# Routing of a mixture-of-experts stage: one-hots in another layout, a token product on another engine, and another order of two steps

## The chip, the cores and the metric

The kernel runs on one core of one Trainium2 chip. The metric is the device time of one execution in microseconds (us), smaller is better. Engines are named as the profile names them: PE (TensorE matmul) and PEld (its weight load), DVE (VectorE), ACT (ScalarE), POOL (GpSimd), SP (SyncE, here only an issuer of DMAs); a "q" behind a name is its sequencer or queue.

## What is computed

Input x is 2 x 1024 rows of 256 numbers. Four stages follow each other, each reading the layer norm of x and adding to x:

```python
x = x + L0_xattn(layernorm(x), ctx)                 # cross attention, 16 heads, 64 keys, relative bias
x = x + L0_ffn(layernorm(x))                        # 8 experts, the best 2 of each row
x = x + L1_xattn(layernorm(x), ctx, ctx, bias)      # cross attention with a bias of 2x16x1024x64
x = x + L1_ffn(layernorm(x))                        # self attention, 4 of 16 heads chosen per batch

def L0_ffn(x, gate_w, w1, b1, w2, b2):
    probs = softmax(x_flat @ gate_w.T)
    topk_probs, topk_idx = top_k(probs, 2)
    hidden = relu(einsum('th,ehf->tef', x_flat, w1) + b1)
    all_out = einsum('tef,efh->teh', hidden, w2) + b2
    y = sum(take_along_axis(all_out, topk_idx) * topk_probs)
```

The change lies in the second stage, between the gate's logits and the first expert's first matmul.

## The kernel before

Every engine has a program of its own, written out by hand in its order; semaphores join them. The 2048 rows are 16 tiles (NT) of 128 rows (P), one row to a partition. The expert stage doesn't compute all experts for all rows. It sorts the 4096 pairs (row, expert) into 39 blocks (NBLK) of 128 pairs, each block of a single expert, and runs the blocks one after the other.

**Routing**, all of it between the last logits and the first block. DVE finds the two best experts of each row (`two_best`, L996 to L1012), PE counts the pairs per tile and expert with two matmuls (L1405, L1406), DVE turns the counts into a place for each pair (L1022 to L1037) and splits the place into a block number and an offset in it (L1038 to L1040, tile `part`, f16). Then the sorted list must be inverted: for block j and offset o, which row stands there? It is done with one-hots and matmuls:

- DVE compares the 32 block numbers of a partition (2 choices x 16 tiles) with 0 to 38: `in_block`, 128 x 32 x 39 in f16, one instruction (L1045).
- ACT multiplies `in_block` with the row numbers (`token`), 16 instructions (L653 to L657).
- DVE compares the 32 offsets with 0 to 127: `at_offset`, 128 x 32 x 128 in f16, two instructions (L1051). It lies in the memory of `hid`; DVE waits ahead of it until the DMAs that read `hid` have landed (L1048).
- DVE sums the exponentials and makes the two weights of each row (L1055 to L1058).
- PE runs dummy matmuls (`keep_awake(44)`, L1407), transposes the weights (L1409), and then does 48 matmuls with `at_offset[:, n, :]` as the stationary and `in_block[:, n, :]` as the moving operand (L1414, 32 of them, and L1416, 16). The first sum, over all n, is the row number of each block and offset.
- DVE turns it into `row_i` (L1062), and then compares the ends of the experts' blocks with 0 to 38 to get the expert of each block (`ends`, L1063 to L1066, in the memory of `hid`), and the addresses for the results (L1069 to L1072).

Comparands are `iota16` (0 to 127 once, f16, step one), broadcast over n; the block numbers and offsets are broadcast along the innermost dimension. In both one-hots n is the slow dimension and the number the fast one.

**Behind the routing** each block is a gather by POOL of 128 rows (`tokens`, L516, waits for `r_rows_set` at L510), a transposition by PE (`c_xT`, L1425), a copy by ACT (L666), 32 matmul passes with the expert's first weights (L1438; ACT and DVE have copied them to `kblk[0]`, L304, after `r_expert_set`), a relu shared by ACT and DVE, 16 passes with the second weights (L1454), a sum and a product on DVE and a scatter-add by POOL (L530). ACT copies the transposed row weights (L659), SP writes them to memory (L365), and POOL reads them back per block (L521) after its first two gathers.

POOL is idle from its last inverse deviation (L502, `some_rstd(0, 2, ...)`) until `row_i`. `kblk[0]` holds keys of the first attention until its last scores, and then nothing until the first expert's weights. PE, between the transposed weights' matmuls and the first block, runs `keep_awake(16)` (L1457).

Of the kernel before, what the change touches and what calls it, by code (L numbers as in the profile page):

```python
# [18 lines left out]
F16 = mybir.dt.float16  # L19
F32R = mybir.dt.float32r  # L20
U32 = mybir.dt.uint32
ALU = mybir.AluOpType
# [3 lines left out]
P = 128  # L26
# [3 lines left out]
NT = B * S // P  # L30
# [9 lines left out]
E, F, TOPK = 8, 1024, 2  # L40
FC = F // P
NBLK = (B * S * TOPK + E * (P - 1)) // P
# [23 lines left out]
def build(nc, a, out):  # L66
    with ExitStack() as ctx:
        def sb(name, shape, dt=F32):
            return ctx.enter_context(nc.sbuf_tensor(name, shape, dt))
# [23 lines left out]
        hT = sb("hT", [P, 2, KC, P])  # L93

        hid = sb("hid", [P, 2, F])
# [15 lines left out]
        weight = sb("weight", [P, TOPK, NT])  # L111
# [4 lines left out]
        iota16 = sb("iota16", [P, P], F16)  # L116
        token = sb("token", [P, NT])
# [5 lines left out]
        row_i = sb("row_i", [P, NBLK], I32)  # L123
# [5 lines left out]
        in_block = sb("in_block", [P, TOPK * NT, NBLK], F16)  # L129
        at_offset = hid[:, :, :].rearrange("p a n -> p (a n)").bitcast(F16).rearrange("p (c n) -> p c n", n=P)  # L130
# [14 lines left out]
        def shaped(space, at, shape):  # L145
# [36 lines left out]
        kblk_flat = [v[:, :, :, :].rearrange("p c b n -> p (c b n)") for v in kblk]  # L182
# [5 lines left out]
        ctxT2 = [v[:, KC * P:(1 + B) * KC * P].rearrange("p (b c n) -> p b c n", b=B, c=KC) for v in ctxTs]  # L188
        w1_now = kblk[0][:, :, :, :].rearrange("p c b n -> p c (b n)")
# [3 lines left out]
        psS = ps("psS", [P, 2, H * M])  # L193
        psP = ps("psP", [P, H * M])
# [60 lines left out]
            tables_set h_out0 h_out1 h_out2 h_out3 r_logit_ps  # L255
# [11 lines left out]
        G = {n: sem(n) for n in names}  # L267
        per_layer = """kv_ps kv_set s_rel
            hT_ps hT q_ps q s_ps s_bias s_max s_sub p pT_ps pT o_ps xb p_half p_quarter p_sum p_rsum scale scaleT_ps scaleT oT y_ps x""".split()
        L = {n: sem("a_" + n) for n in per_layer}  # L270
# [135 lines left out]
        def _(pool):  # L406
# [19 lines left out]
            pool.iota(token[:, :], [[P, NT]], base=1, channel_multiplier=1, allow_small_or_imprecise_dtypes=True)  # L426
# [8 lines left out]
                               base=0, pattern=[[-1, B], [0, P]], channel_multiplier=1)  # L435
# [70 lines left out]


# [78 lines left out]
        def _(act):  # L586
# [66 lines left out]
            act.wait_ge(G["r_one_hot_set"], 1)  # L653
            for t in range(NT):
                slabs = in_block[:, :, :].rearrange("p (k t) n -> p k t n", k=TOPK)[:, :, t, :]
                last = act.mul(slabs, slabs, token[:, t:t + 1])
            last.then_inc(G["r_in_block_set"], 1)  # L657
# [131 lines left out]
        def _(dve):  # L789
# [244 lines left out]
            for k in range(TOPK):  # L1034
# [10 lines left out]
            dve.tensor_tensor(in_block[:, :, :], blocks.unsqueeze(2).to_broadcast([P, TOPK * NT, NBLK]),  # L1045
                              iota16[:, 0:NBLK].unsqueeze(1).to_broadcast([P, TOPK * NT, NBLK]), ALU.is_equal).then_inc(G["r_one_hot_set"], 1)
            for i in range(HN):
                dve.wait_ge(G[f"h_out{i}"], 16 * NG // HN)  # L1048
            for k in range(TOPK):
                n = slice(k * NT, (k + 1) * NT)  # L1050
                dve.tensor_tensor(at_offset[:, n, :], offset[:, n].unsqueeze(2).to_broadcast([P, NT, P]),  # L1051
                                  iota16[:, :].unsqueeze(1).to_broadcast([P, NT, P]), ALU.is_equal).then_inc(G["r_at_offset_set"], 1)

            ends = hid[:, 0, 0:NBLK * E].rearrange("p (j e) -> p j e", e=E)
# [5 lines left out]
            dve.wait_ge(G["r_rows_ps"], 1)  # L1060
            token_no = psS[:, 1, 0:NBLK]
            dve.tensor_scalar(row_i[:, :], token_no, 1.0, 0.0, ALU.subtract, ALU.max).then_inc(G["r_rows_set"], 1)  # L1062
# [3 lines left out]
            dve.tensor_scalar(expert_i[:, :], expert_f[:, :], float(E - 1), None, ALU.min).then_inc(G["r_expert_set"], 1)  # L1066
            dve.wait_ge(G["r_expert_set"], 1)
# [167 lines left out]
        def _(pe):  # L1235
            def transpose(dst, src):
                n = src.shape[0]
                return pe.transpose(dst, src, ident[0:n, 0:n])  # L1238

            def keep_awake(n):  # L1240

                for _ in range(n):
                    pe.matmul(psP[:, 512:512 + P], ident[:, :], ident[:, :], start=True, stop=True)
# [163 lines left out]
            keep_awake(44)  # L1407
            pe.wait_ge(G["r_weight"], 1)
            transpose(psP[0:TOPK * NT, 0:P], weight[:, :, :].rearrange("p k t -> p (k t)")).then_inc(G["r_weightT_ps"], 1)  # L1409
            pe.wait_ge(G["r_in_block_set"], 1)  # L1410
            for n in range(TOPK * NT):
                if n % NT == 0:
                    pe.wait_ge(G["r_at_offset_set"], n // NT + 1)
                pe.matmul(psS[:, 1, 0:NBLK], at_offset[:, n, :], in_block[:, n, :], start=n == 0, stop=n == TOPK * NT - 1)  # L1414
            for n in range(NT, TOPK * NT):
                last = pe.matmul(psS[:, 1, NBLK:2 * NBLK], at_offset[:, n, :], in_block[:, n, :], start=n == NT, stop=n == TOPK * NT - 1)  # L1416
            last.then_inc(G["r_rows_ps"], 1)

# [266 lines left out]
```

## Time and profile before

| | us |
|---|---|
| median of 3 runs (lowest, highest) | 823.17 (821.09, 824.29) |
| the profiled execution: its time | 823.57 |
| its span, first to last instruction | 821.8 |
| PE busy in the span | 764.2 (93%) |
| DVE / ACT / POOL busy | 460.7 / 356.7 / 296.1 |
| mean granted clock of PE | 0.985 of full |

The profile is of one execution. Its time is 1.8 us longer than its span (start and end of the program), and 0.4 us above the median. Busy times are sums over stages that are bound by different things. Start times below are us from the start of the span; the routing lies between about 120 and 141 us of it. A matmul on f32 operands is recorded as two passes, so `keep_awake(44)` is 88 records.

### The profile page before, as it was taken

Reading aid. Unit: us, or ns where it says so; the run is one execution under the profiler, and the core shown is the slowest. Engines: PE = TensorE matmul, PEld = TensorE weight load, DVE = VectorE, ACT = ScalarE, POOL = GpSimd, SP = SyncE. Lnnn points to the kernel's source line nnn. Section 1 sums busy time; section 2 is a strip of 40 time slices with the busy share of each in tenths; the row PEclk is TensorE's granted clock in tenths of the full one; section 3 lists DMA queues with packets and bytes.
Section 4 is the critical chain, followed back from the end, with each engine's and each line's share of the span. In section 5 each row is a group of like instructions: output and inputs, shape, how many; then the busy total and the mean of one; then the engine's idle time right before and its main releaser. Section 6 shows DMA issues by size and latency. Waiting matters only on the chain.

```text
span 821.8 us, 17910 instructions
## 1 busy us (share of the span) xinstructions
PE 764.2 (93%) x6035; PEld 627.4 (76%) x6036; DVE 460.7 (56%) x1074; ACT 356.7 (43%) x724; POOL 296.1 (36%) x307
## 2 busy tenths in 40 slices
PE   7999888999999999999998999778999999999986
PEld 5677678899999999999886777545667776777765
DVE  4888976333333333333326899852556566555563
ACT  2666633333333333333312666542355555555552
POOL 2444412355555555555524888511000101001010
PEclk9999989999999999999999999979999999999999
DMA  8990084122212222212219577100000000000000
GB/s 243 389 340 2 6 263 164 27 39 38 33 32 38 38 38 38 32 33 38 38 20 211 114 199 177 22 2 1 1 7 8 14 6 14 7 8 13 6 14 14
DMA packets 74993, 56.02 MB, mean 68 GB/s; under 512 B 45712, under 2 KB 69856, under 8 KB 74816
## 3 DMA queue, kind: packets, MB, share of 16 engines
q1 hardware_dynamic: 66080, 45.06, 18.8%
q0 software_dynamic: 8736, 10.25, 8.0%
q8 instruction: 30, 0.49, 0.3%
q14 instruction: 19, 0.16, 0.1%
q10 hardware_dynamic: 128, 0.06, 0.0%
HBM read 43.79 MB, written 11.57 MB: 67 GB/s over the span
## 4 chain that ended last, share of the span: by engine, by line
PE 79%; DVE 10%; ACT 3%; issue 3%; POOL 2%; DMA 2%; DVEq 0%; ACTq 0%; POOLq 0%
PE psS L1438 16%; PE psB L1454 16%; PE psP L1238 10%; PE psB L1587 8%; PE psS L1558 7%; PE psB L1336 3%; PE psS L1328 3%; PE psA L1313 2%; ACT experts L760 2%; PE psA L1238 2%; PE psA L1602 2%; PE psS L1504 2%; PE psB L1238 2%; DVE experts L905 1%; DMA hn<-d_h,row_i 1%
## 5 line engine op out<-in xcount | busy, mean ns | idle before, releaser
L1438 PE MATMUL psS<-hT,kblk 128*128 128x128 f32 x1248 | 145.9, 275 | 1.3 <-issue 0.9
L1438 PEld LDWEIGHTS psS<-hT,kblk 128*128 128x128 f32 x1248 | 142.5, 192 | 1.8 <-issue 1.1
L1454 PE MATMUL psB<-experts,hid 128*128 x624 | 141.2, 380 | 0.8 <-DVE y_sb L1085 0.8
L1454 PEld LDWEIGHTS psB<-experts,hid 128*128 128x128 f32 x624 | 115.7, 190 | 15.2 <-issue 1.2
L1238 PEld LDWEIGHTS psP<-ident,experts 128*128 128x128 f32 x768 | 84.3, 141 | 34.1 <-issue 27.5
L1238 PE MATMUL psP<-ident,experts 128*128 128x128 f32 x768 | 102.6, 277 | 6.0 <-ACT experts L613 3.2
L530 POOL DMA_INDIRECT d_x<-y_sb,carry x39 | 63.2, 1620 | 120.4 <-DVE y_sb L1089 120.4
L304 ACT COPY kblk<-experts 128x1024 f32 x39 | 40.8, 1046 | 124.6 <-PE psS L1438 121.1
L574 POOL TENSOR_TENSOR experts<-experts 128x256 f32<-128x256 f32 x16 | 9.8, 612 | 228.3 <-DVE experts L1194 228.3
L304 DVE COPY kblk<-experts 128x1024 f32 x39 | 27.5, 704 | 109.6 <-PE psS L1438 108.7
L1179 DVE TENSOR_REDUCE experts<-psS 128x1 f32<-128x1024 f32 x64 | 78.0, 1220 | 10.0 <-PE psS L1558 10.0
L1188 DVE COPY experts<-psP 128x1024 f32<-128x1024 f32 x32 | 39.2, 1224 | 77.8 <-PE psP L1238 77.8
L752 ACT ACTIVATE experts<-psS,experts 128x1024 f32<-128x1024 f32 x64 | 76.7, 1207 | 7.1 <-DVE experts L1181 7.0
L760 ACT COPY experts<-psP 128x1024 f32<-128x1024 f32 x32 | 32.4, 1012 | 108.2 <-PE psP L1238 108.2
L1558 PE MATMUL psS<-experts 64*128 64x512 f32 x256 | 63.6, 615 | 0.0
L516 POOL DMA_INDIRECT hn<-d_h,row_i x39 | 47.9, 1228 | 38.5 <-DVE row_i L1062 26.0
L1085 DVE TENSOR_TENSOR y_sb<-psB,b_all 128x256 f32<-128x256 f32 x39 | 16.6, 424 | 61.2 <-PE psB L1454 61.2
L1100 DVE TENSOR_SCALAR hid<-psS,b1T 128x128 f32<-128x128 f32 x156 | 43.9, 344 | 10.6 <-issue 7.5
L682 ACT ACTIVATE hid<-psS,b1T 128x128 f32<-128x128 f32 x156 | 44.2, 365 | 5.0 <-PE psS L1438 5.0
L521 POOL DMA_INDIRECT expert_f<-d_w,carry x39 | 38.0, 973 | 11.9 <-issue 11.9
L666 ACT COPY hT<-psA 128x256 f32<-128x256 f32 x39 | 14.5, 373 | 61.0 <-PE psA L1238 61.0
L617 ACT COPY experts<-psP 128x1024 f32<-128x1024 f32 x32 | 32.4, 1013 | 18.3 <-PE psP L1238 18.3
(227 smaller groups left out, 1231.2 us busy)
## 6 DMA issues: line engine op xcount, KB each, us to landing
experts<-L_ffn_w SPq DMA_DIRECT2D x16, 1024.0 KB, 12.8
experts<-fside_Bx16xSxS SPq DMA_DIRECT2D x16, 512.0 KB, 4.4
d_h<-hid SPq DMA_DIRECT2D x8, 256.0 KB, 3.8
d_x<-X SPq DMA_DIRECT2D x8, 256.0 KB, 4.0
out<-X SPq DMA_DIRECT2D x16, 128.0 KB, 1.7
X<-x SPq DMA_DIRECT2D x1, 1536.0 KB, 9.6
X<-d_x SPq DMA_DIRECT2D x1, 1536.0 KB, 9.7
wqo<-laid_wqo SPq DMA_DIRECT2D x2, 512.0 KB, 5.7
```

The lines of the kernel that those rows point to most:

```text
L304: copy(w1_now[:, c, :], experts[:, bass.ds(e, 1), c * F:(c + 1) * F].rearrange("p o n -> p (o n)")).then_inc(done, 1)
L516: pool.indirect_dma_start(out=hn[:, j % 2, :], out_offset=None, in_=d_h, in_offset=bass.IndirectOffsetOnAxis(ap=row_i[:, j:j + 1], axis=0))\
L530: pool.indirect_dma_start(out=d_x, out_offset=bass.IndirectOffsetOnAxis(ap=add_to_i[:, j:j + 1], axis=0), in_=y_sb[:, j % 2, :], in_offset ...
L682: last = act.activation(hid_T[:, r % 2, f, :], psS[:, r % 2, f * P:(f + 1) * P], ACT.Relu, bias=b1T[:, bass.ds(e * FC + f, 1)])
L752: act.activation(probs_e[:, k % 2, :], psS[:, k % 2, :], ACT.Exp, bias=mx_e[:, k % 2, 1:2], scale=score_scale[:, r // TB, 0, k:k + 1], acc ...
L760: act.copy(probsT_e[:, 1], psP[:, :].rearrange("p (c n) -> p c n", c=TB)).then_inc(G["e_pT_act"], 1)
L1179: dve.tensor_reduce(mx_e[:, k % 2, 0:1], psS[:, k % 2, :], AX, ALU.max).then_inc(G["e_mx"], 1)
L1238: return pe.transpose(dst, src, ident[0:n, 0:n])
L1438: last = pe.matmul(psS[:, r % 2, f * P:(f + 1) * P], w1_now[:, c, f * P:(f + 1) * P], hT[:, r % 2, c, :], start=c == 0, stop=c == KC - 1)
L1454: last = pe.matmul(psB[:, 0:D], hid_T[:, r % 2, f, :], experts[:, bass.ds(e, 1), o:o + D].rearrange("p o n -> p (o n)"), start=f == 0, sto ...
L1558: last = pe.matmul(psS[:, u, n * 512:(n + 1) * 512], q_e[p0:p0 + RD, r % 2, j, :], keys_e[p0:p0 + RD, r // TB, j, n * 512:(n + 1) * 512], ...
L1587: last = pe.matmul(psB[p0:p0 + RD, j * P:(j + 1) * P], vals[r // TB][:, c, k * RD:(k + 1) * RD], probsT_e[:, k % 2, c, :], start=c == 0, s ...
```

## The change

The diff, without the declarations of names:

```diff
-        token = sb("token", [P, NT])
+        token16 = sb("token16", [P, TOPK * NT], F16)
-        in_block = sb("in_block", [P, TOPK * NT, NBLK], F16)
-        at_offset = hid[...].bitcast(F16).rearrange("p (c n) -> p c n", n=P)
+        in_block = sb("in_block", [P, NBLK, TOPK * NT], F16)
+        at_offset = hid[...].bitcast(F16).rearrange("p (o c) -> p o c", o=P)
+        number16 = kblk_flat[0].bitcast(F16).rearrange("p (o c) -> p o c", o=P)
 # POOL, at the start
-            pool.iota(token[:, :], [[P, NT]], base=1, channel_multiplier=1, ...)
+            pool.iota(token16[:, :].rearrange("p (k t) -> p k t", k=TOPK), [[0, TOPK], [P, NT]], base=1, channel_multiplier=1, ...)
 # POOL, behind some_rstd(0, 2, NT - 2, NT)
+            pool.wait_ge(L["s_ps"], NT)
+            pool.iota(number16[:, :, :], [[1, P], [0, TOPK * NT]], base=0, channel_multiplier=0, ...).then_inc(G["number16_set"], 1)
 # ACT
-            act.wait_ge(G["r_one_hot_set"], 1)
-            for t in range(NT):
-                slabs = in_block[:, :, :].rearrange("p (k t) n -> p k t n", k=TOPK)[:, :, t, :]
-                last = act.mul(slabs, slabs, token[:, t:t + 1])
-            last.then_inc(G["r_in_block_set"], 1)
 # DVE
-            dve.tensor_tensor(in_block[:, :, :], blocks.unsqueeze(2).to_broadcast([P, TOPK * NT, NBLK]),
-                              iota16[:, 0:NBLK].unsqueeze(1).to_broadcast([P, TOPK * NT, NBLK]), ALU.is_equal).then_inc(G["r_one_hot_set"], 1)
+            dve.wait_ge(G["number16_set"], 1)
+            dve.tensor_tensor(in_block[:, :, :], blocks.unsqueeze(1).to_broadcast([P, NBLK, TOPK * NT]),
+                              number16[:, 0:NBLK, :], ALU.is_equal).then_inc(G["r_one_hot_set"], 1)
+            dve.wait_ge(G["r_one_hot_set"], 1)
+            dve.tensor_tensor(in_block[:, :, :], in_block[:, :, :], token16[:, :].unsqueeze(1).to_broadcast([P, NBLK, TOPK * NT]),
+                              ALU.mult).then_inc(G["r_in_block_set"], 1)
             ...
             for k in range(TOPK):
                 n = slice(k * NT, (k + 1) * NT)
-                dve.tensor_tensor(at_offset[:, n, :], offset[:, n].unsqueeze(2).to_broadcast([P, NT, P]),
-                                  iota16[:, :].unsqueeze(1).to_broadcast([P, NT, P]), ALU.is_equal).then_inc(G["r_at_offset_set"], 1)
-            ends = hid[:, 0, 0:NBLK * E].rearrange("p (j e) -> p j e", e=E)
+                dve.tensor_tensor(at_offset[:, :, n], offset[:, n].unsqueeze(1).to_broadcast([P, P, NT]),
+                                  number16[:, :, n], ALU.is_equal).then_inc(G["r_at_offset_set"], 1)
             # the weights of the rows, as before (L1055 to L1058)
-            dve.wait_ge(G["r_rows_ps"], 1)
-            token_no = psS[:, 1, 0:NBLK]
-            dve.tensor_scalar(row_i[:, :], token_no, 1.0, 0.0, ALU.subtract, ALU.max).then_inc(G["r_rows_set"], 1)
+            ends = hT[...].rearrange("p (j e) -> p j e", e=E)
             # ends, expert_f, expert_i, as before (L1063 to L1066)
+            dve.wait_ge(G["r_rows_ps"], 1)
+            token_no = psS[:, 1, 0:NBLK]
+            dve.tensor_scalar(row_i[:, :], token_no, 1.0, 0.0, ALU.subtract, ALU.max).then_inc(G["r_rows_set"], 1)
 # PE
-            keep_awake(44)
-            pe.wait_ge(G["r_weight"], 1)
-            transpose(psP[0:TOPK * NT, 0:P], weight[:, :, :].rearrange("p k t -> p (k t)")).then_inc(G["r_weightT_ps"], 1)
+            keep_awake(32)
             pe.wait_ge(G["r_in_block_set"], 1)
             for n in range(TOPK * NT):
                 if n % NT == 0:
                     pe.wait_ge(G["r_at_offset_set"], n // NT + 1)
-                pe.matmul(psS[:, 1, 0:NBLK], at_offset[:, n, :], in_block[:, n, :], start=n == 0, stop=n == TOPK * NT - 1)
+                pe.matmul(psS[:, 1, 0:NBLK], at_offset[:, :, n], in_block[:, :, n], start=n == 0, stop=n == TOPK * NT - 1)
             # the second sum, n from NT on, with the same change of indices
             last.then_inc(G["r_rows_ps"], 1)
+            pe.wait_ge(G["r_weight"], 1)
+            transpose(psP[0:TOPK * NT, 0:P], weight[:, :, :].rearrange("p k t -> p (k t)")).then_inc(G["r_weightT_ps"], 1)
```

In words: both one-hots now have n as the fast dimension (32 columns of 2 bytes, or 16 of them at a time) and the number as the slow one. The comparand is a table of 128 x 32 numbers written by POOL. Every operand of the four DVE instructions steps by one element in its innermost dimension. A column of a matmul operand now lies 32 elements (64 bytes) from the next. The product with the row numbers is one DVE instruction instead of 16 on ACT. PE does the 48 row matmuls ahead of the transposition of the weights, with 12 dummy matmuls fewer ahead of them; DVE finds the experts of the blocks ahead of `row_i`.

## Rows read from the trace of the kernel before

**Rows 1.** The page: the chain that ended last, share of the span by engine
```profile
PE 79%; DVE 10%; ACT 3%; issue 3%; POOL 2%; DMA 2%; DVEq 0%; ACTq 0%; POOLq 0%
```

**Rows 2.** Chain of waits, 118 to 152 us: start, length (us), what
```profile
130.34 4.49 DVE hid L1051 x2
...
135.95 0.81 PE psS L1414 x32
136.76 0.42 PE psS L1416 x16
...
137.20 0.21 DVE row_i L1062
...
137.47 0.87 issue
138.34 3.05 DMA hn<-d_h,row_i
...
142.40 3.84 PE psS L1438 x32
```

**Rows 3.** Timeline, 116 to 152 us: start, length (us), engine, line, instruction, count
```profile
123.82 11.32 PE L1243 MATMUL psP<-ident 128*128 128x128 f32 x88
...
128.96 1.46 DVE L1045 TENSOR_TENSOR in_block<-part,iota 128x1248 f16<-128x1248 f16 x1
130.34 4.49 DVE L1051 TENSOR_TENSOR hid<-part,iota 128x2048 f16<-128x2048 f16 x2
130.46 4.12 ACT L656 ACTIVATE in_block<-in_block,token 128x78 f16<-128x78 f16 x16 [6.14 <-DVE in_block L1045]
134.75 0.36 DVE L991 TENSOR_REDUCE small<-logit 128x16 f32<-128x128 f32 x1
...
135.43 0.18 DVE L1058 TENSOR_TENSOR weight<-weight,small 128x16 f32<-128x16 f32 x1
...
137.01 3.82 PE L1243 MATMUL psP<-ident 128*128 128x128 f32 x32
...
137.31 0.47 DVE L1063 TENSOR_TENSOR hid<-nblk,iota 128x312 f32<-128x312 f32 x1
...
138.34 0.22 DVE L1066 TENSOR_SCALAR expert_i<-expert_f 128x39 int32<-128x39 f32 x1
...
140.20 0.69 DVE L304 COPY kblk<-experts 128x1024 f32 x1 [0.91 <-issue]
```

**Rows 4.** Groups by form, 120 to 142 us: busy us, mean ns | idle before
```profile
L1051 DVE TENSOR_TENSOR hid<-part,iota 128x2048 f16<-128x2048 f16 x2 | 4.5, 2282 | 0.0
...
L1045 DVE TENSOR_TENSOR in_block<-part,iota 128x1248 f16<-128x1248 f16 x1 | 1.5, 1457 | 0.0
...
L304 DVE COPY kblk<-experts 128x1024 f32 x1 | 0.7, 694 | 0.9 <-issue 0.9
...
L1035 DVE TENSOR_TENSOR rc<-hot,rb 128x128 f32<-128x128 f32 x2 | 0.6, 292 | 0.1
```

**Rows 5.** Timeline of POOL, 0 to 14 us
```profile
2.54 0.24 POOL L424 IOTA iota<- 128x128 f32 x1
...
3.01 0.14 POOL L427 IOTA spare_row<- 128x1 f32 x1
```

**Rows 6.** Timeline of POOL, 90 to 128 us (nothing of POOL behind this row)
```profile
111.37 0.96 POOL L502 TENSOR_TENSOR inv_std<-var_eps,minus_half 128x2 f32<-128x2 f32 x1 [5.28 <-DVE var_eps L854]
```

**Rows 7.** Windows: length, busy (count) PE, PEld, DVE, ACT, POOL; PE clock, DMA share, GB/s
```profile
131.00:133.00 2.00, 2.00 (x21) 2.00 (x20) 2.00 (x2) 2.00 (x10) 0.00 (x0) 1.00 0.08 28
...
147.00:149.00 2.00, 1.12 (x8) 0.92 (x9) 1.22 (x5) 1.85 (x5) 1.46 (x2) 1.00 0.10 20
```

**Rows 8.** Timeline in the expert loop, 375 to 405 us
```profile
376.66 1.31 POOL L516 DMA_INDIRECT hn<-d_h,row_i  x1 [0.30 <-issue]
...
377.16 0.69 DVE L304 COPY kblk<-experts 128x1024 f32 x1 [2.71 <-PE psS L1438]
...
391.15 0.99 POOL L516 DMA_INDIRECT hn<-d_h,row_i  x1 [0.30 <-issue]
```

More of the change, by code:

```diff
@@ L128, in build @@
         weightT = ra[0:TOPK * NT, :, :].rearrange("p e t -> p (e t)")
-        in_block = sb("in_block", [P, TOPK * NT, NBLK], F16)
-        at_offset = hid[:, :, :].rearrange("p a n -> p (a n)").bitcast(F16).rearrange("p (c n) -> p c n", n=P)
+        in_block = sb("in_block", [P, NBLK, TOPK * NT], F16)
+        at_offset = hid[:, :, :].rearrange("p a n -> p (a n)").bitcast(F16).rearrange("p (o c) -> p o c", o=P)
         hn_g = hid[:, :, :].rearrange("p a (b i d) -> p (a b) i d", b=2, i=2)
@@ L254, in build @@
             y_added r_weight r_weightT_ps r_weightT weights_kept r_to_set
-            tables_set h_out0 h_out1 h_out2 h_out3 r_logit_ps
+            tables_set number16_set h_out0 h_out1 h_out2 h_out3 r_logit_ps
             r_less r_exp r_hot16 r_rank_ps r_rows_ps r_rows_set r_expert_set r_in_block_set r_one_hot_set r_parts_set r_at_offset_set
@@ L425, in _ @@
             pool.iota(iota16[:, :], [[1, P]], base=0, channel_multiplier=0, allow_small_or_imprecise_dtypes=True)
-            pool.iota(token[:, :], [[P, NT]], base=1, channel_multiplier=1, allow_small_or_imprecise_dtypes=True)
+            pool.iota(token16[:, :].rearrange("p (k t) -> p k t", k=TOPK), [[0, TOPK], [P, NT]], base=1, channel_multiplier=1,
+                      allow_small_or_imprecise_dtypes=True)
             pool.iota(spare_row[:, :], [[1, 1]], base=B * S + 1, channel_multiplier=1, allow_small_or_imprecise_dtypes=True)
@@ L505, in _ @@
             some_rstd(0, 2, NT - 2, NT)
+            pool.wait_ge(L["s_ps"], NT)
+            pool.iota(number16[:, :, :], [[1, P], [0, TOPK * NT]], base=0, channel_multiplier=0,
+                      allow_small_or_imprecise_dtypes=True).then_inc(G["number16_set"], 1)
             for i in range(HN):
@@ L1058, in _ @@
             dve.tensor_tensor(weight[:, 1, :], weight[:, 0, :], small[:, 3, :], ALU.mult).then_inc(G["r_weight"], 1)
-            dve.wait_ge(G["r_rows_ps"], 1)
-            token_no = psS[:, 1, 0:NBLK]
-            dve.tensor_scalar(row_i[:, :], token_no, 1.0, 0.0, ALU.subtract, ALU.max).then_inc(G["r_rows_set"], 1)
+            ends = hT[:, :, :, :].rearrange("p a c n -> p (a c n)")[:, 0:NBLK * E].rearrange("p (j e) -> p j e", e=E)
             link(dve.tensor_tensor(ends, nblk[:, 1, :].unsqueeze(1).to_broadcast([P, NBLK, E]),
@@ L1413, in _ @@
                     pe.wait_ge(G["r_at_offset_set"], n // NT + 1)
-                pe.matmul(psS[:, 1, 0:NBLK], at_offset[:, n, :], in_block[:, n, :], start=n == 0, stop=n == TOPK * NT - 1)
+                pe.matmul(psS[:, 1, 0:NBLK], at_offset[:, :, n], in_block[:, :, n], start=n == 0, stop=n == TOPK * NT - 1)
             for n in range(NT, TOPK * NT):
-                last = pe.matmul(psS[:, 1, NBLK:2 * NBLK], at_offset[:, n, :], in_block[:, n, :], start=n == NT, stop=n == TOPK * NT - 1)
+                last = pe.matmul(psS[:, 1, NBLK:2 * NBLK], at_offset[:, :, n], in_block[:, :, n], start=n == NT, stop=n == TOPK * NT - 1)
             last.then_inc(G["r_rows_ps"], 1)
+            pe.wait_ge(G["r_weight"], 1)
+            transpose(psP[0:TOPK * NT, 0:P], weight[:, :, :].rearrange("p k t -> p (k t)")).then_inc(G["r_weightT_ps"], 1)
             def c_xT(j, r):
```

## The prediction, made before the changed kernel was run

> **What bounds the kernel now.** I read the page's chain of waits first: the work that ended last is PE for 79% of the span and DVE for 10% [rows 1]. The change touches neither PE's large stages nor the loops, so the question is whether its stretch lies on the chain at all. The chain of 118 to 152 us says that it does: one-hots, row matmuls, `row_i`, gather, first expert matmuls follow each other with no other branch between [rows 2]. Behind 142.40 us PE goes through 39 blocks that wait for nothing else of the routing; a microsecond won before it is a microsecond won at the end. The timeline then shows the stretch instruction by instruction [rows 3]. The time that the change can alter is from the start of the one-hots, 128.96, to the start of `row_i`, 137.20: 8.24 us, 1% of the span. From `row_i` to the first matmul of block 0 pass another 5.2 us (0.9 until POOL issues, 3.05 gather, transposition and copy), which the change leaves as they are [rows 2].
>
> In these 8.24 us DVE is the bound until 135.61: `in_block` 1.46, both `at_offset` 4.49, the weights' three operations to 135.61. Then PE is: transposition and 48 matmuls, which start only behind it although their operands were there at 134.83, because the transposition stands in front and waits for the weights [rows 2, 3]. ACT's 16 products run beside `at_offset` and end at 134.58, before it: hidden.
>
> **The change part by part.**
>
> *DVE's price per element.* In the old form 1248 elements take 1457 ns and 2048 take 2282 [rows 4]: 825 ns for 800 elements, 1.03 ns each, and 170 ns fixed. The new form is in no row. Upper bound: the rate stays, 1457 and 2282. Lower bound: the fastest DVE rate of the trace, the copy of 1024 elements in 694 ns [rows 4], (694 - 170) / 1024 = 0.51 ns each; this gives 170 + 1248 x 0.51 = 0.81 us and 170 + 2048 x 0.51 = 1.22 us. I take the lower one. What the slow form has and the copy has not is an operand whose innermost step is zero (`part` broadcast), and this the change removes. Against it: `rc<-hot,rb`, two inputs with unit steps, takes 292 ns for 128 elements, (292 - 170) / 128 = 0.95 ns each, the slow rate; but in f32, while all new operands have two bytes. So unit steps alone don't do it, and the two bytes must.
>
> The Trainium skill ("VectorE: DVE Perf Modes", The perf-mode tier table) says that `tensor_tensor` doubles its rate with 16-bit operands of unit step, and stays single in f32; the trace agrees on its f32 half (292 ns), and no row here shows the other. By it the sum would be -2.0 us, as below; by the trace's two-input rate in f32 it would be +1.35 (the first rival).
>
> *DVE's sequence*, from 128.96. Compare 0.81, product 0.81 with a self-wait of 0.02 ahead: 130.60. An instruction that needn't wait starts some 0.07 before its predecessor's end (130.34 against 130.42) [rows 3]. Two `at_offset` of 1.22, two such overlaps: 132.9. Weights: from L991's start 134.75 to L1058's end 135.61, 0.86 us, started 0.08 early: 133.7. Experts of the blocks: from 137.31 to 138.56, 1.25 us [rows 3], again 0.08 early: 134.9, and `row_i` may start 0.1 before that last end, **134.85**. They stood behind `row_i` before and cost its path nothing; now they stand in front and cost 1.2.
>
> *PE's sequence.* `keep_awake(44)` ends at 135.14 [rows 3]. Twelve matmuls fewer are 24 records; two microseconds of it hold about 19 whole ones [rows 7] (its 21 counts the cut ones), so 0.107 each, 2.6 us: it ends near 132.5, and its successor can enter at 132.4. The 48 row matmuls go at (0.81 + 0.42) / 48 = 26 ns each [rows 2], the last lasting 0.18. The first 16 are through at 132.8, the other 32 wait for the second `at_offset` (132.9) and end at 133.9. This is before DVE asks (134.85). Now the price that no row shows: columns of both operands 64 bytes apart. Lower bound: 26 ns as now. Upper bound: the pace of the f32 passes, a full reload of 128 columns each, 3.82 / 32 = 119 ns [rows 3]. I take 26, from the row that it is nearest to: same type, same columns, same count. Slack: 132.4 + 48 s + 0.18 = 134.85 gives s = 47 ns; up to there the stride is free.
>
> The Trainium skill speaks against this edit ("SBUF — State Buffer", Specifications (TRN2)): SBUF gives full bandwidth only if at least two accesses in turn fall in the same 16 bytes; here every one falls in another. It gives no figure for PE, and no row has such an operand.
>
> *What costs nothing, and behind what.* The table: an iota of 128 elements takes 0.24, one of a single element 0.14 [rows 5], so 0.0008 per element, about 3.4 us for 4096. POOL is free at 112.3 and has nothing until `row_i` [rows 6]; even at four times the price it would be done before 128.96. Its wait for the last scores has long passed, and behind it in the queue are only the waits for `hid`'s DMAs and `row_i`. The iota of `token16` adds 16 elements, 13 ns, at 3 us. ACT's 4.12 us vanish, off the path. The transposition of the weights moves behind the rows: weights at 133.7, rows done 133.9, so ACT copies and SP writes them near 134.5, 1.7 earlier than now; POOL asks for them after its second gather. SP has nothing behind this write until the last block. ACT's copy of the first weights waits for `expert_i` (134.95 instead of 138.56): earlier still. `keep_awake(16)`, 3.82 [rows 3], is over at 138.1, ahead of the gather. The expert weights' DMAs are over: from 131 on the DMA engines are busy for 0.08 of the time [rows 7].
>
> *What gets nearer.* DVE's copy of the first weights starts 3.0 us behind the start of `row_i` (140.20) [rows 3], and 1.25 of them were the experts' operations: now 1.75 behind, at 136.6, to 137.3. Gather 0 is issued by POOL from 134.85 + 0.2 + 0.93 = 136.0 on, for 1.2 us: the two now overlap. In the loop a gather's issue beside this copy takes 1.31 us, one without it 0.99 [rows 8]: +0.32. Lower bound nothing (the first issue takes 1.24 now, without a copy beside it), upper bound the whole 0.69 of the copy. I take 0.35. The gather lands at 139.4.
>
> *The sum.* `row_i`: one-hots and product end at 132.9 instead of 134.83, -1.9; behind them weights and experts up to `row_i` take 1.95 instead of 0.8, +1.15; PE's transposition and matmuls (135.61 to 137.20) are no longer in front, -1.6: 137.20 to 134.85, -2.35. Collision at the gather +0.35. **-2.0 us.** Against the profiled execution 823.57 - 2.0 = 821.6; that execution lies 0.4 above the median, so 823.17 - 2.0 = **821.2**.
>
> **The rivals.**
>
> *DVE keeps its rate* (compare, product and `at_offset` at 1.03 ns). 128.96 + 1.46 + 0.02 + 1.46 = 131.9, two of 2.2 more: 136.3, weights and experts 1.95: `row_i` at 138.2, +1.0 us, +1.35 with the collision: 824.5. For it: the two-input f32 row; against it, the copy. Chance 0.08.
>
> *PE pays for the stride and becomes the bound, in part.* Between 47 and 96 ns per matmul `row_i` follows PE: at 70, 132.4 + 3.36 + 0.18 = 135.9, -1.3 us, -0.9 with the collision: 822.2. The trace has no strided operand for or against. Chance 0.27. The rule of the Trainium skill on 16 bytes ("SBUF — State Buffer", above) would make this case.
>
> *The other side: PE pays more.* Place: L1414 and L1416. From s with 132.4 + 48 s + 0.18 = 137.20, s = 96 ns (88 with the collision), the kernel is slower than before; at the f32 pace, 119 ns, `row_i` is at 138.3, **+1.1 us, +1.45 with the collision: 824.6**. For it the f16 loads, at 26 ns a matmul now, would have to fall to the pace of f32. Chance 0.12.
>
> *The change doesn't do what it says*: the table is late. It would need 16.6 us for 4096 elements, five times the price of the rows. 0.02.
>
> *The clock.* PE's granted clock is 1.00 from 131 on [rows 7]. The new order leaves PE waiting from 138.1 to 139.4, against 140.83 to 141.4 now; at 147:149 PE is busy for 1.12 of 2.00 us and keeps 1.00 [rows 7]. A drop to the lower level over the first block would double its 3.84 us [rows 2]: -2.0 + 3.8 = +1.8, 825.0. 0.04.
>
> **How the numbers follow.** Forecast 0.47 (821.2), the rivals 0.08, 0.27, 0.12, 0.02, 0.04: none of them leaves 821 to 825 by its own size. Measurement of this kernel can tell about 0.5%, 4.1 us, from no change. To each case comes the spread of the runs, 1.6 us to either side (821.09 to 824.29). The range: below, 821.2 - 0.35 (no collision) - 1.85 for the spread, 819.0; above, the slow rivals, 824.6. About 0.1 lies outside on each side. Faster by over 0.5% (below 819.1): the forecast plus a lucky 2 us, 0.10. Slower (above 827.3): the slow rivals plus 2.7 us, 0.04. Within: 0.86.
>
> **What the profile after would show.** Compare and product near 810 ns, `at_offset` near 1220 (right), or 1457 and 2282 (wrong: DVE's rate). The distance between the row matmuls: 26 ns, below 47 (free), or above (PE bounds). `row_i` waits for nothing of PE's if the forecast holds; an idle time in front of it, put down to L1416, is the second or third rival. Its start near 134.85 and block 0's first matmul near 140.4 (142.40 now). The iota at 112.3 for 3 to 4 us with DVE's operations beside it unchanged. Wrong altogether: a total that moves while `row_i` moves by another amount, which would say that something behind the first block gave or took time.

## The result, and the profile after

The changed kernel takes **827.44 us** (median of 7 runs, 826.23 to 832.09) against 823.21 (7 runs, 821.09 to 824.58): ratio 1.0056, 95% interval 1.0034 to 1.0077. It is 4.2 us slower, where 2.0 us less were forecast, in a range that ended at 824.6. The profiled execution took 826.23 us, and its span is 824.5.

The page's chain by engine, beside [rows 1]:

```profile
PE 73%; DVE 10%; POOL 6%; issue 4%; ACT 3%; DMA 2%; DVEq 0%; POOLq 0%; ACTq 0%
```

The timeline of the changed kernel, 110 to 150 us (lines L1247, L1416, L1418, L1070 are L1243, L1414, L1416, L1062 of before), beside [rows 3, 6]:

```profile
111.10 6.57 DVE L865 TENSOR_SCALAR hid<-X,moments,inv_std 128x256 f32<-128x256 f32 x8
111.23 0.96 POOL L504 TENSOR_TENSOR inv_std<-var_eps,minus_half 128x2 f32<-128x2 f32 x1 [5.28 <-DVE var_eps L854]
...
112.04 4.21 POOL L510 IOTA kblk<- 128x4096 f16 x1
...
116.45 1.11 PE L1242 MATMUL psS<-ident,hid 128*128 128x128 f32 x4 [3.02 <-DVE hid L865]
...
125.72 0.23 DVE L1001 COPY logit<-psA 128x64 f32<-128x64 f32 x1 [4.67 <-PE psA L1294]
...
129.43 9.16 PE L1247 MATMUL psP<-ident 128*128 128x128 f32 x64
...
134.57 0.81 DVE L1046 TENSOR_TENSOR in_block<-part,kblk 128x1248 f16<-128x1248 f16 x1
135.41 0.81 DVE L1049 TENSOR_TENSOR in_block<-in_block,token 128x1248 f16<-128x1248 f16 x1
136.14 2.35 DVE L1055 TENSOR_TENSOR hid<-part,kblk 128x2048 f16<-128x2048 f16 x2
...
141.91 0.20 DVE L1070 TENSOR_SCALAR row_i<-psS 128x39 int32<-128x39 f32 x1 [1.49 <-PE psS L1418]
```

The same places in the kernel before:

```profile
111.24 2.67 DVE L865 TENSOR_SCALAR hid<-X,moments,inv_std 128x256 f32<-128x256 f32 x8
...
113.42 0.63 PE L1238 MATMUL psS<-ident,hid 128*128 128x128 f32 x4
...
120.11 0.22 DVE L1001 COPY logit<-psA 128x64 f32<-128x64 f32 x1 [2.81 <-PE psA L1290]
```

The one-hots take what was forecast for them. But they start at 134.57 instead of 128.96, 5.6 us late, and the lines above say where that begins: the eight `group_normed` instructions (L865) that took 2.67 us before take 6.57. One of them stands still for as long as POOL's iota runs. The view of that line (min/median/max, in ns):

```profile
L865 DVE TENSOR_SCALAR hid<-X,moments,inv_std x32: 393/404/4317, 100.7 to 547.8; 128x256 f32<-128x256 f32 x32
...
  PE psS L1242: 5.9, 3
```

404 ns is the median, and 4317 is the one beside the iota (4.21 us from 112.04). PE waits 3.02 us for it. The trace of the kernel before already had this in small, far from the edit:

```profile
525.65 1.25 DVE L865 TENSOR_SCALAR hid<-X,moments,inv_std 128x256 f32<-128x256 f32 x2
525.70 0.73 POOL L473 TENSOR_TENSOR X<-X,projb 128x256 f32<-128x256 f32 x1
```

Of these two `group_normed` one takes 403 ns and the other 927, beside a POOL instruction of 0.73 us (`table_behind_norm` has the same pair, 1.25 beside 0.74 us). That POOL's instruction is the cause there was not tested. The windows of the same kernel (length, busy and count of PE, PEld, DVE, ACT, POOL, then PE's clock, DMA share, GB/s) show the second price:

```profile
112.00:116.00 4.00, 1.43 (x14) 1.33 (x13) 4.00 (x2) 0.59 (x1) 4.00 (x2) 1.00 0.87 232
116.00:120.00 4.00, 3.55 (x18) 3.56 (x18) 3.70 (x14) 0.59 (x1) 0.25 (x1) 0.51 0.87 306
120.00:122.00 2.00, 2.00 (x12) 2.00 (x11) 0.93 (x4) 0.59 (x1) 0.00 (x0) 0.50 0.54 155
```

PE was busy for 1.43 of the first 4 us, and in the windows from 116 on its granted clock is 0.51 and 0.50, the lower of its two levels (1.2 and 2.4 GHz), so the rest of the gate runs at half clock. The same stretch before the change (windows of the kernel before):

```profile
114.00:116.00 2.00, 2.00 (x22) 2.00 (x20) 1.73 (x8) 1.17 (x2) 0.00 (x0) 1.00 1.02 183
116.00:118.00 2.00, 2.00 (x13) 2.00 (x13) 1.16 (x5) 0.58 (x1) 0.00 (x0) 0.56 1.04 260
```

There the clock fell too, at 116 and with PE busy, but by then most of the gate was through. Whether PE's wait made the clock fall in the changed kernel is therefore not shown; what is shown is that the wait left more of the gate to be done after the fall. In numbers, from the start of the eight `group_normed`: PE's transposition that waited begins 5.35 us behind it (before 2.18), the gate's last result is copied 9.27 us after that (before 6.69), and the one-hots follow 8.85 us later in both. So of 5.75 us, 3.17 are the hold's and 2.58 the half clock's over more of the gate.

The chain of the changed kernel, beside [rows 2]:

```profile
129.64 8.96 PE psP L1247 x64
138.59 2.18 PE psS L1416 x32
140.78 1.11 PE psS L1418 x16
...
141.91 0.21 DVE row_i L1070
...
142.18 0.87 issue
143.05 3.08 DMA hn<-d_h,row_i
...
147.14 3.84 PE psS L1442 x32
```

`row_i` starts 7.34 us behind the one-hots, before 8.24. Two things of PE stand there now: `keep_awake(32)`, which ended at 138.6 because part of it ran at half clock, and the row matmuls at 2.18 / 32 = 68 ns each instead of 26. In all `row_i` is +5.6 - 0.9 = 4.7 us late, and block 0 starts at 147.14 instead of 142.40. In the two profiled executions 2.7 of the 4.7 us are left at the end. Of the missing 2.0, 1.4 are a chance of the kernel before's execution: its last group of 32 matmuls took 3.37 us at a granted clock of 0.57, against 1.99 us at 1.00 in the changed one's. The medians differ by 4.2.

### The profile page after: what moved, and what is told of

Its sections match the earlier page's. It is cut to its first block, busy times and chain, and to the rows that moved or that the text cites. A ratio compares the mean times of both kernels' runs of the same rounds, so it can differ in the third digit from the quotient of the medians.

```text
span 824.5 us, 17849 instructions
## 1 busy us (share of the span) xinstructions
PE 764.8 (93%) x6011; PEld 627.9 (76%) x6012; DVE 462.6 (56%) x1075; ACT 353.1 (43%) x708; POOL 300.3 (36%) x308
## 4 chain that ended last, share of the span: by engine, by line
PE 73%; DVE 10%; POOL 6%; issue 4%; ACT 3%; DMA 2%; DVEq 0%; POOLq 0%; ACTq 0%
PE psS L1442 16%; PE psB L1458 16%; PE psP L1242 9%; PE psB L1591 8%; PE psS L1562 7%; POOL experts L470 3%; ACT experts L760 2%; PE psP L1247 2%; POOL experts L457 2%; PE psS L1508 2%; PE psA L1606 2%; DVE experts L905 2%; PE psB L1340 2%; PE psA L1242 1%; PE psS L1332 1%
## 5 line engine op out<-in xcount | busy, mean ns | idle before, releaser
L760 ACT COPY experts<-psP 128x1024 f32<-128x1024 f32 x32 | 32.4, 1012 | 108.2 <-PE psP L1242 108.2
L443 POOL TENSOR_TENSOR lnst<-lnst,minus_half 128x1 f32<-128x1 f32 x32 | 17.7, 552 | 62.8 <-ACT experts L616 27.5
```

Source lines behind the costliest of these rows:

```text
L760: act.copy(probsT_e[:, 1], psP[:, :].rearrange("p (c n) -> p c n", c=TB)).then_inc(G["e_pT_act"], 1)
```

## The experiments

For every traced kernel two stretches are given: **A** runs from the start of the last eight `group_normed` to the start of the one-hots (before 128.96 - 111.24 = 17.7, changed 23.5), and **B** from there to the start of `row_i` (8.24 and 7.34).

| kernel | A, us | B, us | time, and before's in the same comparison, us | ratio (95%) |
|---|---|---|---|---|
| changed | 23.5 | 7.3 | 827.44, 823.21 | 1.0056 (1.0034 to 1.0077) |
| before_plus_table | 23.5 | 8.6 | 831.06, 825.05 | 1.0077 (1.0055 to 1.0099) |
| table_behind_norm | 16.8 | 7.8 | 822.06, 825.05 | 0.9965 (0.9945 to 0.9985) |
| table_at_start | 17.9 | 8.3 | 823.15, 825.05 | 0.9985 (0.9954 to 1.0015) |
| hold_awake | 20.7 | 7.2 | 823.26, 824.59 | 0.9990 (0.9968 to 1.0011) |
| order_alone | 16.0 | 8.3 | 823.15, 824.59 | 0.9989 (0.9964 to 1.0015) |
| pairs | 16.0 | 5.8 | 822.05, 824.59 | 0.9967 (0.9943 to 0.9991) |
| pairs_again | 16.8 | 5.7 | 822.74, 825.47 | 0.9964 (0.9945 to 0.9983) |
| pairs_two_sums | 16.0 | 4.9 | 821.09, 825.47 | 0.9943 (0.9923 to 0.9964) |
| gate_awake | 19.0 | 5.9 | 822.50, 825.47 | 0.9967 (0.9946 to 0.9987) |

A differs with PE's clock too, among kernels that have no table at 112 us. It is 16.0 in the three traces (`order_alone`, `pairs`, `pairs_two_sums`) where the clock stays up to the last gate matmul, 16.8 to 17.9 where it falls late in the gate, and 20 to 20.4 where it falls at 114 (`stride_moving`, `table_at_start_ka24`). `gate_awake`'s 19.0 holds its own dummy matmuls as well. Where only A differs in this way, the intervals decide and not one trace.

**The table alone.** On the kernel before:

```diff
             some_rstd(0, 2, NT - 2, NT)
+            pool.wait_ge(L["s_ps"], NT)
+            pool.iota(number16[:, :, :], [[1, P], [0, TOPK * NT]], ...)
```

The edit also makes ACT and DVE wait for the table (`number16_set`) ahead of the first weights' copies. That wait was long over when they came: the table was done at 117.5, and the copies begin at 146.

> The kernel before, and POOL writes the table of 128 x 32 numbers as in the changed kernel; nobody reads it. Theory A (while POOL runs the iota, DVE's group_normed stands still; PE then waits, its clock falls and the gate and the dummy matmuls run at half clock): L865 has one instruction of over 4 us, the one-hots start near 134.6 instead of 128.96, and the time is about 5.6 us above before, 828.8. Theory B (the table is harmless; the changed kernel lost its time in the row matmuls and the new order): one-hots at 128.96, time as before, 823.2.

Its timeline, 108 to 156 us:

```profile
112.33 6.57 DVE L869 TENSOR_SCALAR hid<-X,moments,inv_std 128x256 f32<-128x256 f32 x8
...
113.26 4.21 POOL L508 IOTA kblk<- 128x4096 f16 x1
...
117.67 1.12 PE L1243 MATMUL psS<-ident,hid 128*128 128x128 f32 x4 [3.02 <-DVE hid L869]
```

These are the same 6.57, 4.21 and 3.02 us, with 6.0 us more on the time and nothing that reads the table. Theory B is out: the iota alone costs the 4.2 us of the whole change or more. The two ratios stand in different comparisons and their intervals overlap; of the 1.8 us between them, stretch B (8.6 against 7.3) accounts for 1.3.

**The same iota, one wait later.**

```diff
             pool.wait_ge(L["s_ps"], NT)
+            pool.wait_ge(A["h"], NG)
             pool.iota(number16[:, :, :], ...)
```

> The changed kernel with POOL's iota held back until DVE has finished the last group_normed (about 113.9 us), so it runs beside two_best. Theory A1 (POOL holds only those DVE operations that run at two elements per cycle from one source, like group_normed): two_best(0) is not held, one-hots start near 129.0, row matmuls bound row_i at 72 ns each: 132.4 + 48 x 0.072 + 0.24 = 136.1, 1.1 us before 137.2, time about 822. Theory A2 (it holds any DVE operation): two_best(0) waits until 118.1 and ends near 121.5 instead of 117.3, the second half starts 1.4 us late, time about 823.5. Theory B: no change against the changed kernel, 827.4.

The timeline of this kernel, whole, and of DVE alone:

```profile
111.71 2.69 DVE L866 TENSOR_SCALAR hid<-X,moments,inv_std 128x256 f32<-128x256 f32 x8
...
114.54 4.17 POOL L511 IOTA kblk<- 128x4096 f16 x1 [1.74 <-DVE hid L866]
```
```profile
114.57 0.26 DVE L992 TENSOR_REDUCE small<-logit 128x8 f32<-128x64 f32 x1
114.86 0.23 DVE L1006 TENSOR_TENSOR ra<-logit,small 128x64 f32<-128x64 f32 x1
115.12 0.22 DVE L1007 SCALAR_TENSOR_TENSOR ra<-ra,iota 128x64 f32<-128x64 f32 x1
```

The iota takes as long, and DVE's reduction and two-input operations beside it keep their 0.22 to 0.26 us, as without it. So this is theory A1: what POOL's iota holds is not DVE as such but only some of its operations. Held was the f32 `tensor_scalar` with one tensor source (4317 ns against 404). One source alone doesn't decide it, for the `tensor_reduce` has one too, from SBUF to SBUF, and ran its 0.26 us beside the iota. One wait turns the ratio from 1.0056 to 0.9965, an interval of 1.2 to 4.5 us less than before. That the time comes out at the 822 that the theory had named is partly luck: it expected 1.1 us less than before, and measured are 3.0.

The Trainium skill ("SBUF — State Buffer", SBUF: two separate sides) has the rule: DVE and GpSimd share one pair of SBUF ports, whoever starts first keeps it for its whole instruction, and DVE wants it in its two-port modes; with two SBUF inputs only against a GpSimd operation that reads SBUF. The trace agrees as far as it goes (4317 ns against 404, and 0.23 us undisturbed beside an iota, which reads nothing). That the mode of the instruction is what decides stays the page's word, since no run here changes the mode alone, and the traces don't say which POOL instructions do it: POOL's 0.96 us `tensor_tensor` on 128x2 elements, beside the same eight `group_normed` in the kernel before, leaves them at 2.67 us.

**The table elsewhere, and smaller.** The table has 8 equal columns here, stands in the memory of `y_sb` and is written at the start; the compares broadcast it four times:

```diff
-            pool.iota(number16[:, :, :], [[1, P], [0, TOPK * NT]], ...)     # at 112 us
+            pool.iota(number16[:, :, :], [[1, P], [0, 8]], ...)             # at 4.6 us, behind tables_set
```

> The changed kernel with a table of 8 equal columns instead of 32, 2 KB in the memory of y_sb, written by POOL at 4.6 us when DVE has nothing; the one-hots read it four times over (compares in rows of 8). Theory A: nothing holds DVE at 112 us, one-hots at 129.0, compares still at 810 and 1220 ns, row_i near 136.1, time about 822, 1.1 below before. Theory B: 827.4 as the changed kernel. If rows of 8 cost DVE its double rate: 1457 and 2282 ns, row_i near 138.2.

The compares take 0.81 and 2.35 / 2 us, so rows of 8 keep the rate. Nothing is held (A is 17.9). B is 8.3, though: `keep_awake(32)` ended at 133.83, 5.0 us behind the one-hots, and 48 matmuls at 68 ns follow. The time is 1.9 us under before's, with an interval from 3.8 less to 1.2 more: it can be told neither from before nor from the 1.1 us less that were expected.

> The kernel with the table at the start and 64-byte strides, with keep_awake(24) instead of 32. There the row matmuls began when keep_awake(32) ended (133.83) though both operands were ready at 132.8, and then took 3.3 us. If the dummy matmuls stand in the way: the row matmuls begin up to 1.7 earlier, when the first at_offset is ready (2.8 us behind the start of the one-hots), and row_i comes 7.0 us behind that start or earlier instead of 8.27.

In its trace the row matmuls begin at 135.09, 2.9 us behind the one-hots (132.16), and B is 6.4 against 8.3: the eight dummy matmuls less were worth 1.85 us there. A was 20.4, with the clock down from 114, and the time 823.42. The row matmuls themselves, and PE's clock in two stretches of them:

```profile
135.09 2.36 PE L1417 MATMUL psS<-in_block,hid 128*128 128x39 f16 x32 [0.67 <-DVE hid L1055]
137.28 1.27 PE L1419 MATMUL psS<-in_block,hid 128*128 128x39 f16 x16
138.37 0.39 PE L1243 MATMUL psP<-ident,weight 128*32 128x128 f32 x1
...
135.10:137.30 2.20, 2.20 (x33) 2.20 (x34) 2.11 (x5) 0.00 (x0) 0.00 (x0) 1.00 0.03 7
137.75:138.50 0.75, 0.75 (x13) 0.75 (x12) 0.22 (x2) 0.00 (x0) 0.00 (x0) 0.50 0.00 0
```

The first 32 take 2.19 / 32 = 68 ns each at a clock of 1.00, and the last 16, which run for most of their time at 0.50, take 1.09 / 16 = 68 ns too, the same 1.09 us as at a clock of 1.00 in the changed kernel.

**What PE pays for the stride.** On the kernel before, one operand's layout at a time (`stride_stationary`: `at_offset`, `stride_moving`: `in_block`):

```diff
-        at_offset = hid[...].rearrange("p (c n) -> p c n", n=P)
+        at_offset = hid[...].rearrange("p (n c) -> p c n", n=P)
```

> The kernel before with only at_offset laid out as in the changed kernel (columns of the stationary operand 64 bytes apart; in_block as before). If the stationary operand's stride makes the 72 ns per row matmul of the changed kernel: 72 ns here. If the moving operand's does: 26 ns. DVE's writes of at_offset, 64 bytes apart each, may take longer than 2282 ns.

> The kernel before with only in_block laid out as in the changed kernel (39 columns of the moving operand 64 bytes apart, stationary operand contiguous). The stationary operand's stride alone made 61 ns per row matmul (at half clock), both together 68. If the moving operand's stride is hidden behind the load: 26 to 30 ns here; if it costs by itself: 40 to 70. DVE and ACT write 2 of every 64 bytes: L1045 about 1248 x 4.4 = 5.5 us if their price is as for at_offset (9.0 us for 2048).

The timeline of the first, then of the second:

```profile
130.45 18.00 DVE L1051 TENSOR_TENSOR hid<-part,iota 128x2048 f16<-128x2048 f16 x2
...
149.22 2.15 PE L1414 MATMUL psS<-in_block,hid 128*128 128x39 f16 x32
151.20 1.17 PE L1416 MATMUL psS<-in_block,hid 128*128 128x39 f16 x16
```
```profile
131.55 5.67 DVE L1045 TENSOR_TENSOR in_block<-part,iota 128x1248 f16<-128x1248 f16 x1
...
143.07 2.36 PE L1414 MATMUL psS<-in_block,hid 128*128 128x39 f16 x32 [0.31 <-ACT in_block L656]
145.26 1.28 PE L1416 MATMUL psS<-in_block,hid 128*128 128x39 f16 x16
```

From the start of the 32 to that of the 16: 1.98 / 32 = 62 ns with the stationary operand's stride, 2.19 / 32 = 68 ns with the moving one's. PE was at its lower clock in both stretches (0.50), in the changed kernel at 1.00, but `table_at_start_ka24` has both strides at either clock, and 68 ns at both. So at 0.50 it is 62, 68 and, with both, 68: the two overlap, and the slower one counts. How much of the 62 the half clock alone would take stays open, since near columns ran at 0.50 in no run. The expectation of 26 to 30 for a hidden stride fell. Each of the two kernels was run once. Beside it: DVE writing single 2-byte elements 64 bytes apart takes 9.0 us for 2048 (2.28 before) and 5.67 for 1248 (1.46 before).

**Pairs.** What DVE needs is a unit step, what PE needs is near columns. Both have it if only two choices of n lie side by side:

```diff
-        in_block = sb("in_block", [P, NBLK, TOPK * NT], F16)
-        at_offset = hid[...].rearrange("p (o c) -> p o c", o=P)
+        in_block = sb("in_block", [P, NT, NBLK, 2], F16)
+        at_offset = hid[...].rearrange("p (g o c) -> p g o c", o=P, c=2)
-                pe.matmul(..., at_offset[:, :, n], in_block[:, :, n], ...)
+                pe.matmul(..., at_offset[:, n // 2, :, n % 2], in_block[:, n // 2, :, n % 2], ...)
```

The table is 128 x 2 numbers in this layout, written at 4.6 us into `y_sb`.

> Table, one-hots and product in pairs: both one-hots lie as [pair of n][number][2], so each instruction's innermost run is 2 elements of unit step and PE's columns lie 4 bytes apart instead of 64; the table is 128 x 2, written by POOL at 4.6 us. If only unit steps and two bytes make DVE's rate: 810 and 1220 ns as in the changed kernel; if short runs cost: more, at worst 1457 and 2282. If the 64 bytes made the 68 ns per row matmul: 26 to 35 ns here. Then rows are done at 132.9 (end of keep_awake(32), as measured with the table at the start: 133.8) + 48 x 0.026 + 0.2 = 134.3 to 135.3, row_i at 134.9 to 135.3, 2 us before 137.2: 821.2, the time that was forecast for the change.

Timeline:

```profile
125.57 0.81 DVE L1045 TENSOR_TENSOR in_block<-part,y_sb 128x1248 f16<-128x1248 f16 x1
126.41 0.81 DVE L1048 TENSOR_TENSOR in_block<-in_block,token 128x1248 f16<-128x1248 f16 x1
127.23 2.36 DVE L1055 TENSOR_TENSOR hid<-part,y_sb 128x2048 f16<-128x2048 f16 x2
129.86 0.97 PE L1416 MATMUL psS<-in_block,hid 128*128 128x39 f16 x32
130.67 0.56 PE L1418 MATMUL psS<-in_block,hid 128*128 128x39 f16 x16
...
131.41 0.19 DVE L1070 TENSOR_SCALAR row_i<-psS 128x39 int32<-128x39 f32 x1
```

Rows of two elements keep DVE's double rate, columns 4 bytes apart cost PE nothing: (130.67 - 129.86) / 32 = 25 ns, and `row_i` waits for nobody. B is 5.84, 2.4 less than before: the saving that was forecast for the change (2.35), in a layout in which the forecast's assumptions hold. The same kernel was measured again beside those built on it:

> The pairs kernel once more, beside the two that are built on it: its own time on this chip. Expected 2.3 us below before if the saving of 2.4 us from one-hots to row_i (8.24 to 5.84) reaches the end; the first comparison gave 822.05 against 824.59.

The two ratios are 0.9967 and 0.9964, that is 2.5 and 2.7 us less than before, as expected.

**The order alone**, on the kernel before: the row matmuls ahead of the transposition, experts ahead of `row_i`.

> The kernel before with the new order alone: PE does the row matmuls ahead of the weights' transposition, DVE the experts of the blocks ahead of row_i; keep_awake(44), layouts and ACT's products as before. One-hots ready 134.83; keep_awake ends 135.1, rows done by 135.1 + 48 x 0.026 + 0.18 = 136.5; DVE is ready for row_i at 134.83 + 0.8 + 1.15 = 136.8 instead of 137.2: 0.4 earlier, time 822.8. Rival (putting the experts' 1.2 us in front of row_i costs more than the transposition in front of the rows did): row_i later than 137.2.

B is 8.3, not the 7.8 expected: `keep_awake(44)` ended 6.9 us behind the one-hots here, and the first `at_offset` began 0.23 us late, waiting for the DMA of `hid` to land. The time can't be told from before; the order has no effect that these runs show.

**The held time filled with dummies.** On the changed kernel:

```diff
+                if g == 4:
+                    keep_awake(14)
                 if g + 1 < NG:
                     g_hT(0, g + 1, g + 1)
```

> The changed kernel with 14 dummy matmuls on PE (3.0 us at full clock) put where PE waits for the normed group that DVE is held in. Of the 5.6 us by which the changed kernel's one-hots start late (134.57 against 128.96), the hold is 3.8 (last group_normed ends at 117.67 instead of 113.9). Theory C (the other 1.8 us is PE's clock, which falls after the idle 3 us, so that the gate's matmuls run at half clock): PE stays at 1.00 to about 118, one-hots near 132.8, time about 1.8 below the changed kernel, 825.6. Theory D (the clock falls there anyway, as it does in the kernel before at about 115 to 118 while PE is busy): one-hots at 134.6 or later, 827.4.

```profile
114.00:116.00 2.00, 2.00 (x12) 2.00 (x10) 2.00 (x1) 0.00 (x0) 2.00 (x1) 0.50 1.11 267
116.00:118.00 2.00, 2.00 (x14) 2.00 (x14) 2.00 (x6) 0.00 (x0) 0.57 (x1) 0.66 0.92 361
118.00:120.00 2.00, 2.00 (x21) 2.00 (x20) 1.76 (x9) 0.59 (x1) 0.00 (x0) 1.00 0.92 281
```

Neither theory was exact. DVE is held as before (L865: 6.58). The clock did fall, at 114, while PE was busy, but it came back during the dummies, at about 117, and the gate ran at full clock: A is 20.7 instead of 23.5. The dummies had their own price: PE's transposition that waited begins 7.01 us behind the eight `group_normed` instead of 5.35, and from it to the gate's last result it is 4.94 us at full clock instead of 9.27. So filling a wait with dummies gave back more than it cost, 2.8 us net on A. The ratio falls from 1.0056 to 0.9990, in two comparisons, which is 5.4 us, of which stretches A and B show 2.9; where the others come from stays open, beyond that all ten runs had a mean clock of 0.987 to 0.991 and the changed kernel's 0.979 to 0.984.

**Keeping the gate awake.** On the pairs kernel, one dummy matmul behind the groups 2, 4 and 6.

> The pairs kernel with one dummy matmul behind three of the gate's groups (0.2 us each at full clock). In the traces the stretch from the last group_normed run's start to the one-hots took 16.0 us where PE's clock stayed at 1.00 to the last gate matmul, 17.7 to 17.9 where it fell at about 115 or 116, 20.0 where it fell at 114. If the dummies keep the clock up more often: a narrower spread and a median about 1 below pairs, 821. If the fall doesn't depend on them: 0.4 to 0.6 slower than pairs, or the same where the DMA of d_h ends last.

The spread is no narrower (820.10 to 827.73), and the median, 822.50, is that of the pairs kernel beside it (822.74). In its trace the clock fell between 116 and 118 all the same, so these three dummies didn't hold it up.

**The best version.** The pairs kernel, with `row_i` released by the first sum alone:

```diff
+            last.then_inc(G["r_rows_ps"], 1)                      # behind the first 32 matmuls
-                last = pe.matmul(psS[:, 1, NBLK:2 * NBLK], ...)
+                last = pe.matmul(psS[:, 1, 512:512 + NBLK], ...)   # another PSUM bank
-            # DVE: experts, wait for the rows, row_i
+            # DVE: wait for the rows, row_i, experts, wait for the second sum, second
-            keep_awake(32)
+            keep_awake(28)
```

> The pairs kernel; row_i waits only for the first 32 row matmuls (the second sum goes to another PSUM bank with a signal of its own), DVE makes row_i ahead of the blocks' experts again, and keep_awake is 28. If in the pairs kernel DVE's experts (1.15 us) and the last 16 matmuls (0.42) stood on the path: row_i 0.9 earlier, 4.9 to 5.1 us behind the start of the one-hots instead of 5.84 (8.24 in the kernel before); time 821.2, against 822.05 for pairs. Rival (the first expert's weights or the row weights become the bound once row_i is early): row_i earlier but block 0's first matmul not.

B is 4.9 us and block 0 starts 5.24 behind `row_i`, as before (5.20), so nothing else took over. Ratio 0.9943 (0.9923 to 0.9964): 4.7 us less than before, faster than both kernels. Against the pairs kernel in the same comparison it is 1.7 us less (821.09 and 822.74), with intervals that overlap. In its trace, as in that of `order_alone`, the gate is quick enough for the next bound to show:

```profile
129.17 2.36 DVE L1055 TENSOR_TENSOR hid<-part,y_sb 128x2048 f16<-128x2048 f16 x2 [0.16 <-DMA d_h<-hid]
```

## Why the prediction was wrong

**The step that failed** is "What costs nothing": the table. The prediction put its cost at nothing because its place was found free on POOL's side; its length was off by a quarter (3.4 us forecast, 4.21), and the text even asked for "DVE's operations beside it unchanged" as the sign. What it didn't do was read what DVE had at 112 us and whether the two engines can work at once. DVE was in its eight `group_normed`, PE was to take them next, and one of them stood still as long as the iota ran. The eight took 3.9 us longer, PE's transposition came 3.17 us later, and with the half clock's 2.58 over the gate behind it that is 5.75 us on stretch A, where the forecast had 0. `before_plus_table` shows it by itself (+6.0 us), `table_behind_norm` takes it away with one wait (3.0 us less than before). The rival on the table asked only whether it would be late, and it never was; no rival had it in the way of somebody else.

**DVE's rate** was right, with the chosen lower bound (0.81 and 1.22 us forecast, 0.81 and 1.22 measured). The rival of the single rate is out.

**PE's stride** is a second step that failed: the value taken, 26 ns, was wrong, and 68 lies in the second rival, "in part" (it used 70). That rival was to give -0.9 us. `table_behind_norm` is the change without the hold: its stretch B is 0.5 shorter than before's, its ratio of 0.9965 says 2.9 us less, with an interval from 1.2 to 4.5. So its time gained more than B shows. In its trace A was 0.9 shorter too, with the clock, but whether that is more than the chance of one execution stays open. The rule of the Trainium skill on 16 bytes ("SBUF — State Buffer", Specifications (TRN2)) spoke for it, and the runs agree: 62 to 68 ns with columns 64 bytes apart, 25 with columns 4 bytes apart.

**PE's sequence**: `keep_awake(32)` was to end 3.4 us behind the one-hots, worked out from records at full clock. It ended 4.0 us behind them in the changed kernel and 5.0 in `table_at_start`, with part of it at the lower clock. In `table_at_start_ka24`, with eight dummies less, the row matmuls waited for DVE alone and began 2.9 us behind the one-hots. So in the changed kernel the dummies cost some 1.1 us of stretch B (an estimate from the two starts). In the pairs kernel, at 25 ns, they ended 4.3 us behind the one-hots and held nothing up.

**The collision** at the gather, +0.35 us, was not there. The gather's issue took 1.24 us, and it landed after 3.08 us (1.24 and 3.05 before). What took longer there was DVE's f32 copy from SBUF to SBUF beside it, 0.95 us instead of 0.69, off the path.

**The sum** without the table's hold was right: the pairs kernel, where both rates are as assumed, has 5.84 us on stretch B where the forecast had 5.9, which is 2.4 us less than before, and 2.5 to 2.7 us less on the time.

## What to carry to other kernels

Before a long POOL instruction is put into a gap of POOL's, read what DVE does in that gap: an f32 `tensor_scalar` of DVE stood still for the whole 4.2 us of an iota that read nothing and that nobody was waiting for, and one wait that moved it by some 2 us, beside DVE's reduction and two-input operations, removed the loss. The maximum in a line's min/median/max is where to look for such a hold in the trace of before: 927 ns beside a median of 404 ns stood there. A layout has a writer and a reader: make the innermost run just long enough for the writer's fast rate (two elements were enough here) so that the reader's columns stay near each other. Dummy matmuls that keep a clock up are a term of the path as soon as the work behind them is ready earlier, and they last longer at the lower clock.

## What was not expected of the hardware

- In most of the traces PE's granted clock fell to its lower level at 114 to 118 us, in the gate (matmuls with 8 columns), at a different moment in each. In the kernel before, PE was busy for the whole of the windows around the fall. In three traces (`order_alone`, `pairs`, `pairs_two_sums`) it stayed at 1.00 through the gate. Stretch A moves between 16.0 and 20.4 us with it in kernels that don't differ there. The runs of one kernel follow their mean clock: of `pairs`, 817.39 us at 0.991 and 824.23 at 0.981.
- The strided row matmuls of `table_at_start_ka24` take 68 ns each at a granted clock of 1.00 and at 0.50 alike: halving the clock costs them nothing.
- An iota of 256 elements takes 1.51 us at 4.6 us of the span, one of 1024 takes 1.61, one of 4096 takes 4.21; 128 elements took 0.24 [rows 5]. The number of elements alone doesn't give the price.
- DVE's writes of single 2-byte elements 64 bytes apart run at 4.4 ns per element, a quarter of its rate for adjacent ones; ACT's 16 products of 78 elements each with the same steps took 767 ns each in the mean, 348 before.
